# Up products ahead of the first gelu, and another order of ScalarE's early work, in a fused WKV and mixture-of-experts layer

## What was changed

Six fp32 up products (n = 0 to 5) are issued ahead of the loop. The products n and n + 3 go to two quarters of the same `up` bank, so none of them waits for a gelu, and each of the first three gelus waits for the product that shares its bank. `key_T(3)` and `result_T(1)` go from n = 2 to n = 4, `early_x(1)` from n = 4 to n = 6. On ScalarE `early_exp(1)` goes behind the last `table_grow` and the last two `early_values`; the copy of the first bank of normed rows for tile 1 (`x_full(1)`) goes from ahead of gelu 6 to behind the third reciprocal; that reciprocal keeps its place behind gelu 7, and the fourth behind gelu 12. Three casts of the biases go from behind gelu 10 to behind gelu 14, and some `table_relu` go to other places.

```diff
@@ -384,12 +384,17 @@
                 return i // 3 if i % 3 == 2 else PRE + 2 * (i // 3) + i % 3
             return i
 
-        RESULT_AT = {2: 1, 8: 2, 14: 3}
-        X_AT = {4: 1, 10: 2, 16: 3}
+        RESULT_AT = {4: 1, 8: 2, 14: 3}
+        X_AT = {6: 1, 10: 2, 16: 3}
 
         def piece(n):
 
             at = n // RING % 2
+            return slice(P * at, P * at + P)
+
+        def up_piece(n):
+
+            at = n // RING if n < 2 * RING else 0
             return slice(P * at, P * at + P)
 
         def late_half(c):
@@ -802,9 +807,10 @@
                 i, p = divmod(n, PRE)
                 pe.wait_ge(pw1_in[p], 16)
                 pe.wait_ge(xf_ok, i + 1)
-                need(pe, pre_h, n - 2)
+                if n >= 2 * RING:
+                    pe.wait_ge(pre_h, n - 2)
                 for k in range(KC):
-                    last = nc.tensor.matmul(up[n % RING][:, 0:P], early_w1(p)[:, P * k:P * k + P], xf[:, k, P * i:P * i + P],
+                    last = nc.tensor.matmul(up[n % RING][:, up_piece(n)], early_w1(p)[:, P * k:P * k + P], xf[:, k, P * i:P * i + P],
                                             start=k == 0, stop=k == KC - 1)
                 last.then_inc(pre_up, 1)
 
@@ -819,15 +825,16 @@
             pe.wait_ge(v_ok, HT + 1)
             pre_up_product(0)
             key_T(2)
-            pre_up_product(1)
+            for n in range(1, 2 * RING):
+                pre_up_product(n)
             for n in range(N0):
-                if n == 2:
+                if n == 4:
                     key_T(3)
                 if n in RESULT_AT:
                     result_T(RESULT_AT[n])
                 if n in X_AT:
                     early_x(X_AT[n])
-                if n + 2 < N0:
+                if 2 * RING <= n + 2 < N0:
                     pre_up_product(n + 2)
                 pre_down_product(n)
             block_ready(0)
@@ -1088,9 +1095,9 @@
             def pre_gelu(n):
                 p = n % PRE
                 act.wait_ge(b1_ok, 1)
-                act.wait_ge(pre_up, n + 1)
+                act.wait_ge(pre_up, n + 1 + RING if n < RING else n + 1)
                 need(act, pre_down, n - 5)
-                nc.scalar.activation(hf[:, n % RING, piece(n)], up[n % RING][:, 0:P], ACT.Gelu,
+                nc.scalar.activation(hf[:, n % RING, piece(n)], up[n % RING][:, up_piece(n)], ACT.Gelu,
                                      bias=b1_col[:, p:p + 1]).then_inc(pre_h, 1)
 
             first_keep()
@@ -1102,11 +1109,11 @@
             for b in range(CB // 2 - 1):
                 table_grow(b)
             early_reciprocal(0)
-            early_exp(1)
             for b in range(CB // 2 - 1, CB):
                 table_grow(b)
             for i in range(HT, TB):
                 early_values(i)
+            early_exp(1)
             act.wait_ge(b1_ps, 1)
             nc.scalar.copy(b1_col[:], misc[:, 0:CH]).then_inc(b1_ok, 1)
             for b in range(4):
@@ -1116,37 +1123,38 @@
                 table_relu(b)
             early_exp(2)
             early_reciprocal(1)
-            for n in range(3):
+            for n in range(5):
                 pre_gelu(n)
-            for n in range(3, 6):
+            for n in range(5, 7):
                 pre_gelu(n)
-                table_relu(n + 4)
-            x_full(1)
-            pre_gelu(6)
+                table_relu(n + 2)
             pre_gelu(7)
             nc.scalar.preload_act_table_set("natural_log_exp_and_others")
             early_reciprocal(2)
+            x_full(1)
             early_exp(3)
             pre_gelu(8)
             x_hi_again(0)
+            table_relu(9)
             pre_gelu(9)
             table_relu(10)
             x_hi_again(1)
             pre_gelu(10)
             table_relu(11)
-            act.wait_ge(c_in, 16 * 10)
-            for at in (0, 32, 64):
-                nc.scalar.copy(bias_r[at:at + 32], bias_f[at:at + 32]).then_inc(bias_hi, 1)
-            for n in range(11, 13):
-                pre_gelu(n)
-                table_relu(n + 1)
+            pre_gelu(11)
+            table_relu(12)
+            pre_gelu(12)
             nc.scalar.preload_act_table_set("natural_log_exp_and_others")
             early_reciprocal(3)
             x_hi(2, 1, 2, x_bank[2])
             pre_gelu(13)
+            table_relu(13)
             table_relu(14)
             pre_gelu(14)
             table_relu(15)
+            act.wait_ge(c_in, 16 * 10)
+            for at in (0, 32, 64):
+                nc.scalar.copy(bias_r[at:at + 32], bias_f[at:at + 32]).then_inc(bias_hi, 1)
             for n in range(15, N0):
                 pre_gelu(n)
                 split_w1(n - 15, n - 15)
```

## What the kernel has to compute

```python
x = x + wkv(w, u, k=layernorm(x), v=ctx)      # per channel: a scan over the 128 steps of a sequence
t = layernorm(x).reshape(-1, 512)             # 2048 tokens
gates = softmax(t @ gate_w + gate_b); topv, topi = top_k(gates, 2)
routed = combine(gelu(t @ ew1 + eb1) @ ew2 + eb2, topv, topi)         # 16 experts, hidden 128
shared = sum over s of gelu(t @ sw1[s] + sb1[s]) @ sw2[s] + sb2[s]    # s = 0, 1, hidden 2048
x = x + shared + routed
```

## Where the time went without the edit

| what | value |
|---|---|
| median of 3 runs (lowest, highest) | 869.34 us (869.12, 870.53) |
| the profiled execution: its time, its span | 869.32 us, 867.7 us |
| TensorE, VectorE, ScalarE busy over the span | 97%, 69%, 54% |
| TensorE busy 40 to 50 us, 50 to 60 us | 8.71 us, 9.63 us |
| TensorE busy 100 to 200 us | 100.00 us |
| the first split up product (L638) starts | 68.74 us |

### Profiler output for the unedited kernel

The page is one execution under the profiler, slowest core; times in us unless marked ns, Lnnn a source line. Parts: engine busy times, 40 slices in busy tenths (PEclk is TensorE's granted clock), DMA queues, the critical chain, the costliest instruction groups (busy, mean ns, idle before and its releaser), DMA issues.

```text
span 867.7 us, 14418 instructions
## 1 busy us (share of the span) xinstructions
PE 842.0 (97%) x4134; PEld 699.5 (81%) x4134; DVE 598.4 (69%) x1280; ACT 471.7 (54%) x843; POOL 192.4 (22%) x229
## 2 busy tenths in 40 slices
PE   3799999999999999999999999999999999999998
PEld 2567888888888888888888888888888889998886
DVE  8887898976677778556787786555687544443684
ACT  4687876454476554445556464345456356556441
POOL 4101000012100000112000002111121488754880
PEclk9999999999999999999999999999999999999999
DMA  8903644377352332584433324555697388868976
GB/s 217 291 30 97 159 133 134 98 153 145 83 164 89 100 107 85 115 199 86 146 111 98 96 86 96 122 101 169 178 230 179 104 255 283 262 212 272 321 220 217
DMA packets 127405, 135.45 MB, mean 156 GB/s; under 512 B 10520, under 2 KB 88912, under 8 KB 126828
## 3 DMA queue, kind: packets, MB, share of 16 engines
q1 hardware_dynamic: 117612, 108.47, 46.5%
q0 software_dynamic: 8784, 25.11, 9.7%
q10 hardware_dynamic: 944, 1.07, 0.4%
HBM read 111.63 MB, written 22.98 MB: 155 GB/s over the span
## 4 chain that ended last, share of the span: by engine, by line
PE 93%; ACT 0%; issue 0%; DVE 0%; ACTq 0%
PE up L638 13%; PE up L640 13%; PE up L639 13%; PE acc L704 13%; PE acc L701 13%; PE acc L699 13%; PE up L890 5%; PE acc L638 1%; PE acc L639 1%; PE acc L640 1%; PE misc L664 1%; PE up L664 1%; PE acc L815 1%; PE misc L723 1%; PE up L807 1%; PE misc L731 0%
## 5 line engine op out<-in xcount | busy, mean ns | idle before, releaser
L638 PE MATMUL up<-xs,w1hi 128*128 128x512 f32 (+1 forms) x512 | 199.0, 389 | 0.0
L640 PE MATMUL up<-xs,w1lo 128*128 128x512 f32 (+1 forms) x512 | 196.2, 383 | 0.0
L639 PE MATMUL up<-xs,w1hi 128*128 128x512 f32 (+1 forms) x512 | 195.7, 382 | 0.0
L699 PE MATMUL acc<-w2hi,hhi 128*128 128x512 f32 x486 | 189.9, 391 | 0.0
L701 PE MATMUL acc<-w2lo,hhi 128*128 128x512 f32 x486 | 189.6, 390 | 0.0
L968 ACT ACTIVATE hhi<-up,b_col 128x512 fp32r<-128x512 f32 x128 | 86.4, 675 | 155.0 <-PE up L640 130.6
L1253 DVE TENSOR_TENSOR hlo<-hf,hhi 128x512 fp32r<-128x512 f32 x128 | 85.7, 669 | 71.9 <-ACT hf L971 30.3
L704 PE MATMUL acc<-w2hi,hlo 128*128 128x512 f32 x486 | 131.0, 390 | 0.0
L638 PEld LDWEIGHTS up<-xs,w1hi 128*128 128x128 f32 x512 | 96.3, 188 | 18.8 <-issue 0.5
L640 PEld LDWEIGHTS up<-xs,w1lo 128*128 128x128 f32 x512 | 96.3, 188 | 18.9
L639 PEld LDWEIGHTS up<-xs,w1hi 128*128 128x128 f32 x512 | 96.5, 188 | 18.2
(11 more groups left out here) (283 smaller groups left out, 1081.1 us busy)
## 6 DMA issues: line engine op xcount, KB each, us to landing
w_raw<-in_L_ffn_sw SPq DMA_DIRECT2D x256, 256.0 KB, 3.1
expert_rows<-ysb SPq DMA_DIRECT2D x47, 256.0 KB, 3.4
xn_rows<-kn POOLq DMA_DIRECT2D x16, 256.0 KB, 7.5
e2raw<-in_L_ffn_ew SPq DMA_DIRECT2D x16, 256.0 KB, 5.1
ew_sb<-in_L_ffn_ew SPq DMA_DIRECT2D x16, 256.0 KB, 6.8
X<-in_x SPq DMA_DIRECT2D x12, 256.0 KB, 7.5
vin<-in_ctx SPq DMA_DIRECT2D x12, 256.0 KB, 11.2
out<-X SPq DMA_DIRECT2D x12, 256.0 KB, 5.1
```

Of the source, the lines that this page charges most:

```text
L638: nc.tensor.matmul(o, lhs[0], rhs[0], start=start, stop=False)
L639: nc.tensor.matmul(o, lhs[0], rhs[1], start=False, stop=False)
L640: return nc.tensor.matmul(o, lhs[1], rhs[0], start=False, stop=stop)
L699: nc.tensor.matmul(acc[t][:], hh, w2hi[:, slot], start=first and (q > 0 or t >= HT) or again, stop=False)
```

## Timing with the edit

Change in run time: -0.26%.

The changed kernel took 867.32 us (median of 14 runs, 866.01 to 868.47) against 869.42 us for the kernel before (14 runs, 868.89 to 870.53). The ratio is 0.9974, with a 95% interval of 0.9966 to 0.9982: 2.1 us less. The profiled execution of the changed kernel took 867.12 us, with a span of 865.5 us.

What follows compares the result with a forecast made beforehand. The prediction took the loop of VectorE's recurrence, ScalarE's reciprocals and TensorE's transposes to bound the kernel up to the first split up product, TensorE over the whole span. Its terms, +0.4 - 1.7 - 0.4 = -1.7 us, gave 867.6 us, range 866.4 to 869.2.

Steps and rivals of the forecast that it cites:

- the loop of VectorE's recurrence, ScalarE's reciprocals and TensorE's transposes: Up to the first split up product, at 68.74 us: this loop holds the kernel; what follows should be unchanged.
- the start of TensorE 2.1 us earlier: First transpose of normed rows, before at 24.84 us: held by VectorE's rows at 22.08 + 0.55, about 2.1 us earlier.
- the result transpose of tile 1 come 0.4 us later: TensorE, behind four down products and the key transpose: near 37.1 us, 0.4 us later than 36.70.
- the 33.2 forecast: Start of TensorE's first down product, behind three more up products of about 0.88 us: 33.2 instead of 33.58 us.
- the wait of 0.92 us for the first gelu: TensorE ahead of the first down product: this wait of 0.92 us goes.
- VectorE's wait of 1.69 us for the third reciprocal: Reciprocal of tile 2: gelu 7 ends near 40.7 instead of 44.9 us, the 1.69 us wait goes, net 1.3 us.
- 0.4 us of VectorE's last wait of 1.09 us: Last result transpose: TensorE comes to it earlier, so some 0.4 us of the 1.09 us wait goes.
- the +0.4, -1.7 and -0.4 of the forecast: Later result transpose of tile 1, vanished wait for tile 2's reciprocal, shorter last wait; sum -1.7 us.
- the last term: VectorE's last wait of 1.09 us: some 0.4 us of it goes.
- two new stalls of TensorE: Near 44 and 47 us: about 1.5 us for tile 1's rows, 1.2 us for tile 2's result, inside TensorE's lead.
- The path to the other side: Stalls near 44 and 47 us slow TensorE's pace, later steps some 2 us late, about 869.9 us; no separate chance.
- The forecast's sum: VectorE's loop up to the first split up product: +0.4 - 1.7 - 0.4 = -1.7 us, hence 867.6 us.

## Review

### Why the prediction was right, and what it had not separated

The cause of the gain is the new place of one exponential on ScalarE. Before, ScalarE, which executes in order, waited 4.23 us for a key transpose with nine table activations and two value copies still to do, and the copy of the bias column stood behind them; TensorE waited 4.19 us for it before it transposed the first normed rows. Now those activations fill ScalarE's wait, the bias column is copied at 21.00 instead of 24.60 us, and TensorE waits only for VectorE's normed rows: it starts at 22.73 instead of 24.84 us. The rows of ScalarE, before and after (L997 and L1004 are the exponential, L1111 and L1118 the copy of the bias column):

```profile
20.45 0.69 ACT L997 ACTIVATE ek<-up,shift 128x512 f32<-128x512 f32 x1 [4.23 <-PE up L759]
21.03 2.73 ACT L1029 ACTIVATE grow<-ramp,w_down 128x128 f32<-128x128 f32 x9
23.66 1.05 ACT L1002 COPY vp<-acc 128x512 f32<-128x512 f32 x2
24.60 0.18 ACT L1111 COPY b_col<-misc 128x32 f32<-128x32 f32 x1
```

```profile
16.08 2.73 ACT L1036 ACTIVATE grow<-ramp,w_down 128x128 f32<-128x128 f32 x9
18.71 1.04 ACT L1009 COPY vp<-acc 128x512 f32<-128x512 f32 x2
20.41 0.69 ACT L1004 ACTIVATE ek<-up,shift 128x512 f32<-128x512 f32 x1 [0.66 <-PE up L764]
21.00 0.18 ACT L1118 COPY b_col<-misc 128x32 f32<-128x32 f32 x1
```

With this edit alone the kernel took 866.59 us (ratio 0.9965, 0.9952 to 0.9977), and with all of the change but this edit 869.25 us (ratio 1.0000, 0.9991 to 1.0009). The whole change took 867.32 us against 869.42, so its other parts added nothing that can be measured.

- The forecast said that up to the first split up product the kernel hangs on the loop of VectorE's recurrence, ScalarE's reciprocals and TensorE's transposes. That held. With the result transpose of tile 1 moved ahead of two down products, and TensorE's work otherwise the same, the kernel took 865.84 us where the whole change took 867.32, and VectorE's later steps were 1.0 us earlier.
- It put the start of TensorE 2.1 us earlier, limited by VectorE. Measured: 2.11 us.
- It had the result transpose of tile 1 come 0.4 us later in spite of that, since two more up products and two more down products stand ahead of it. Measured: 0.09 us, 36.79 against 36.70 us. The term was sized too large by 0.3 us, and the first down product came at 32.85 instead of the 33.2 forecast. From the first transposes to the first up product it took 0.25 us less than before (1.86 against 2.11 us), and products 1 and 2 took 0.23 us less (2.79 against 3.02 us). Against that, the wait of 0.92 us for the first gelu did not go whole: the row of the last up product ends at 29.90 + 2.84 = 32.74 us and the gelu at 32.34 + 0.37 = 32.71 us, and the down product starts at 32.85 us.
- It had VectorE's wait of 1.69 us for the third reciprocal go. It went: the step moved from 47.54 to 45.86 us, 1.68 us earlier, though VectorE's tile had begun 0.09 us late.
- It had 0.4 us of VectorE's last wait of 1.09 us go, as TensorE would come to the last result transpose earlier. This step failed: the wait is 1.09 us after as before. TensorE did reach that transpose 2.05 us earlier (60.40 against 62.45), but the down product ahead of it waits for a gelu that stands behind the fourth reciprocal in ScalarE's list, and VectorE's step waits for the same reciprocal, so both moved together. The gelu, before and after:

```profile
61.01 0.37 ACT L1093 ACTIVATE hf<-up,b_col 128x128 f32<-128x128 f32 x1
```

```profile
58.95 0.37 ACT L1100 ACTIVATE hf<-up,b_col 128x128 f32<-128x128 f32 x1
```

- What went instead is the wait of 0.30 us for the fourth reciprocal, which the forecast had left out. That reciprocal starts at 55.87 instead of 57.93 us: the gelu ahead of it came 1.69 us earlier, and a table activation of 0.48 us no longer stands between the two. VectorE's step behind it moved from 59.25 to 57.20 us, 2.05 us, of which 0.37 us is gained here. So in VectorE's rows the terms are +0.09, -1.77, -0.37 and 0, together 2.05 us less, against the +0.4, -1.7 and -0.4 of the forecast. That the last term has nearly the right size is luck, as it was forecast for a wait that did not change.
- It named two new stalls of TensorE, of 1.5 us for the late copy of tile 1's rows and 1.2 us for the result of tile 2. They measured 1.48 and 0.93 us, but only the first is new: TensorE had waited 0.92 us for that result before. The path to the other side that it named, a slower pace of TensorE after them, did not occur: the granted clock stayed at 1.00. Such a slower pace can occur here all the same. With the copy of tile 1's rows put back ahead of gelu 6, the first stall was gone and the other grew to 2.48 us in one piece; in the profiled execution the granted clock then fell to 0.50 for about 3 us, and the first split up product started 0.96 us later than with the whole change. That kernel took 868.1 us, and as much in the four of its 12 runs whose mean granted clock shows no such fall, so how much of its time is due to the clock is open.
- The forecast's sum reads as if the gain came from the reciprocal, 1.7 us. As an account of where the time sits in VectorE's rows that is true, as a cause it is not. With the exponential moved alone, the wait of 1.69 us stays in full and the gain is there all the same. In the kernel with all of the change but the exponential, the two up and two down products more ahead of the first result transpose delay it by 2.66 us, and the earlier reciprocals give back 1.79 and 0.37 of it in VectorE's rows; the first split up product of that kernel starts at 69.23 us against 68.74 before, which its time of 869.25 us cannot tell from zero.

### What to carry to other kernels

When one engine waits in its list for another, look at what stands behind the wait and does not need it: here a copy of 0.18 us behind an exponential delayed a second engine by 2.1 us. Products issued ahead are no gain in themselves: together with the earlier reciprocals they left the time at 869.25 us against 869.27 for the kernel before. What stands ahead of a transpose that the loop waits for delays the loop: with the exponential left in its old place, two more up and two more down products put it 2.66 us later. And a wait that vanishes from the trace is not yet a gain: set it against how late everything ahead of it has become, and undo the parts one at a time.

### What the runs showed of the hardware

- In the profiled execution of the kernel with the copy of tile 1's rows put back, which has no stall of 1.48 us, the remaining idle time of 2.48 us in one piece was followed by a granted clock of 0.50, and the later work came 0.96 us later; 1.48 and 0.93 us with two products between left the clock at 1.00. Four of the 12 runs of the same kernel show no fall in their mean clock (1.000 against 0.997 or 0.998), so it does not show in every execution.
- Near the start, TensorE's full pace comes at a moment that differs between executions. The same two up products (sixteen instructions) took 3.02 us before and 2.79 us after; 3.04 us with only the exponential put back, 2.13 with only the exponential moved, 2.65 with the rows' copy put back and 3.42 with the result transpose earlier. Two take 0.89 + 1.06 = 1.95 us later on. Up to there the lists of TensorE and ScalarE are the same in the kernels with 2.79, 2.65 and 3.42 us. The Trainium skill, "TensorE: Matmul & The Clock Gate", Part 1, says that the count of slow matmuls at the start differs from run to run of one kernel; no two traces here are of one kernel, but the three numbers of equal lists are in line with it. The profile's granted clock reads 1.00 in these early stretches all the same, so there only the instructions' times show the pace.
- ScalarE's table load took 1.28 us, with 0.02 us between the gelu ahead of it and the load (40.12 + 0.37 to 40.51 us). The Trainium skill, "ScalarE: Activation LUTs", section What ACT_TABLE_LOAD costs, has about 1283 ns for the load, which agrees, and about 1380 ns of drain on top of it, which no gap of this trace shows; the measurement decides.
